# Two softmax phases of a decoder: the weighted values ahead of the second pair of row scores on TensorE

## The chip, the cores and the metric

The kernel runs on one core of a Trainium2 chip. The metric is the device time of one execution in microseconds (us); the figure for a kernel is the median of its runs. TensorE (PE in the profile, with PEld for its weight loads), VectorE (DVE), ScalarE (ACT), GpSimd (POOL) and SyncE (SP, which issues the loads and stores) each run their own queue of instructions in order, and wait for each other through semaphores.

## The reference

Two decoder layers over 32 batches of 128 tokens with 128 features. The change is in the code of the two cross-attentions (one in each layer, 16 heads of 8 features), each followed by a residual and a layer norm:

```python
q = proj(query, Wq, bq); k = proj(key, Wk, bk); v = proj(value, Wv, bv)
scores = jnp.einsum('bhqd,bhkd->bhqk', q, k) / jnp.sqrt(jnp.float32(D_K))
attn = jax.nn.softmax(scores, axis=-1)
out = jnp.einsum('bhqk,bhkd->bhqd', attn, v)
out = out.transpose(0, 2, 1, 3).reshape(B, S, H * D_K)
return jnp.einsum('bsd,ed->bse', out, Wo) + bo
# around it: x = _layernorm(x + attention(x, ctx))
```

The whole is: a linear attention, such a cross-attention, a gated feed-forward (layer 0); an attention on sines and cosines, such a cross-attention, a mixture of experts (layer 1).

## The kernel before, in words

The six parts run one after the other as phases L0a, L0x, L0f, L1a, L1x, L1f. `softmax_attention` makes L0x and L1x; both work on one batch at a time, in software-pipelined slots. Slot t of the loop `for t in STEPS` (t from -3 to 36) handles different batches at different stages, and each engine has its own hand-written order within a slot. `live(n)` is true for batches 0 to 31.

The 16 heads are four groups g of four heads. For each batch the scores are computed twice. First `row_scores` (line 321) makes the scores in bf16, with queries on the partitions, 512 columns for each group: VectorE takes the maximum over the keys (`maxima`, line 478). The maxima are transposed on TensorE (`max_turned`, line 337), copied by ScalarE (line 426), and in a later slot `scores` (lines 300 and 305) makes the scores in f32 with keys on the partitions and subtracts the maxima; ScalarE takes the exponential of each group (`exps`, line 430). One slot later `weighted` (line 345) multiplies the exponentials by the values: 16 products of f32, which the trace shows as 32 matmuls. VectorE transposes the result (`turn`, line 485).

TensorE's order in slot t before the change is:

- `scores(t)`, lines 300 and 305
- `output(t-3)`, lines 353 and 354, the output projection and the residual
- `turned(t+3)`, line 291, the transpose of a new batch
- `row_scores(t+2, (0, 1))`, line 321
- `max_turned(t+1)`, line 337
- `project(t+3)`, lines 329 to 331, the projections of the new batch
- `row_scores(t+2, (2, 3))`, line 321
- `weighted(t-1)`, line 345

VectorE's order in slot t is `turn(t-2)`, `maxima(t+2, 0)`, `maxima(t+2, 1)`, `turn_back(t-2)` (line 492), `moments(t-3)` (lines 497 to 501), `maxima(t+2, 2)`, `maxima(t+2, 3)`. ScalarE's is `norm(t-4)` (line 436), `exps(t, 0)`, the copy of the transposed batch (line 398), `exps(t, 1)`, `exps(t, 2)`, `copy_max(t+1)` (line 426), `exps(t, 3)`, and the copies of the queries, keys and values (lines 404 to 418).

Both kinds of scores share five banks of PSUM in turn, in the order of the list `turns`: the four groups of "keys" of slot t, then the four groups of "rows" of batch t+2, and so on. Whoever writes a bank waits (`bank_free`) for the reader of the group five places earlier. From that, `scores(t+1)` waits before its first matmul, among other things, for `exps(t, 3)` (group 0), `maxima(t+2, 0)` (group 1), `maxima(t+2, 1)` (group 2) and `maxima(t+2, 2)` (group 3). `row_scores(t+2, (2, 3))` waits for `exps(t, 1)` and `exps(t, 2)`. `row_scores(t+2, (0, 1))` waits for `maxima(t+1, 3)` and `exps(t, 0)`. `weighted(t-1)` waits for `exps(t-1, 3)` and for `turn(t-2)`, which empties the bank it writes.

Of the kernel before, what the change touches and what calls it, by code (L numbers as in the profile page):

```python
# [127 lines left out]
def softmax_attention(nc, name, banks, x_in, kv_in, x_out, w_qkvo, b_qkv, b_o, ident, group_rows):  # L128
# [9 lines left out]
    with ph:  # L138
# [44 lines left out]
        def live(n):  # L183
            return 0 <= n < NB
# [4 lines left out]
        def bank_of(kind, n, g):  # L189
            return pool5[place[kind, n, g] % 5][:, :]  # L190

        def bank_free(eng, kind, n, g):

            k = place[kind, n, g] - 5
            if k >= 0:
                kind, n, g = turns[k]
                eng.wait_ge(s_ex if kind == "keys" else s_mx, 4 * n + g + 1)

        @block.sync
        def _(sp):  # L200
            sp.dma_start(idn[:, :], ident).then_inc(first, 16)

            def load(n):
                if n >= 8:
                    sp.wait_ge(s_tr, n - 7)
                    sp.wait_ge(s_xb, n - 7)
                sp.dma_start(x_t[:, n % 8, :], x_in[n]).then_inc(xl[n % 8], 16)
                if n >= 4:
                    sp.wait_ge(s_pj, n - 3)
                sp.dma_start(c_t[:, n % 4, :], kv_in[n]).then_inc(cl[n % 4], 16)  # L210

            load(0)
            load(1)
            for t in STEPS:
                if live(t + 5):
                    load(t + 5)
                o = t - 3
                if live(o):
                    sp.wait_ge(s_ln, o + 1)
                    sp.dma_start(x_out[o], y_t[:, o % 4, :]).then_inc(stored[o % 4], 16)  # L220
            for k in range(4):
                sp.wait_ge(stored[k], 16 * NB // 4)
# [57 lines left out]
        @block.tensor  # L280
        def _(pe):
            pe.wait_ge(first, 16)

            def turned(a):
                pe.wait_ge(xl[a % 8], 16 * (a // 8 + 1))
                if a >= 1:
                    pe.wait_ge(s_q, a)
                    pe.wait_ge(s_k, a)
                    pe.wait_ge(s_v, a)
                    since(pe, s_mc, a - 2)  # L290
                pe.transpose(p_pj[:, 0:P], x_t[:, a % 8, :], idn[:, :]).then_inc(s_tr, 1)

            def scores(t):
                pe.wait_ge(s_qm, t + 1)
                pe.wait_ge(s_mc, t + 1)
                for g in range(4):
                    bank_free(pe, "keys", t, g)
                for g in range(4):
                    rows = slice(32 * g, 32 * g + 32)
                    pe.matmul(bank_of("keys", t, g), kT[rows, t % 4, :], qm[rows, t % 4, :, :], start=True, stop=False,  # L300
                              skip_group_check=True)
                for j in range(4):
                    for g in range(4):
                        rows = slice(32 * g, 32 * g + 32)
                        mm = pe.matmul(bank_of("keys", t, g)[:, j * P:(j + 1) * P], sel[rows, j, :], nmT[rows, t % 2, :],  # L305
                                       start=False, stop=True, skip_group_check=True)
                        if j == 3:
                            mm.then_inc(s_st, 1)

            def row_scores(m, groups):  # L310
                if groups[0] == 0:
                    pe.wait_ge(s_qm, m + 1)
                    pe.wait_ge(s_k, m + 1)
                for g in groups:
                    bank_free(pe, "rows", m, g)
                for j in range(4):
                    for g in groups:
                        rows = slice(32 * g, 32 * g + 32)
                        q_hi = qm[rows, m % 4, j, :].bitcast(BF16)[:, 1:2 * P:2]
                        k_hi = kT[rows, m % 4, :].bitcast(BF16)[:, 1:2 * P:2]  # L320
                        mm = pe.matmul(bank_of("rows", m, g)[:, j * P:(j + 1) * P], q_hi, k_hi, start=True, stop=True,  # L321
                                       skip_group_check=True)
                        if j == 3:
                            mm.then_inc(s_sq, 1)

            def project(a):
                pe.wait_ge(cl[a % 4], 16 * (a // 4 + 1))
                x, c = xT[:, a % 2, :], c_t[:, a % 4, :]
                pe.matmul(p_pj[:, P:2 * P], wq_s, x, start=True, stop=True, skip_group_check=True)
                pe.matmul(p_pj[:, 2 * P:3 * P], wk_s, c, start=True, stop=True, skip_group_check=True)  # L330
                pe.matmul(p_pj[:, 3 * P:4 * P], c, wv_s, start=True, stop=True,
                          skip_group_check=True).then_inc(s_pj, 1)

            def max_turned(w):
                pe.wait_ge(s_mx, 4 * w + 4)
                since(pe, s_mc, w)
                pe.matmul(p_pj[:, 0:P], nmax[:, w % 2, :], idn_b[:, :], start=True, stop=True,
                          skip_group_check=True).then_inc(s_mt, 1)

            def weighted(v):  # L340
                pe.wait_ge(s_ex, 4 * v + 4)
                since(pe, s_pt, v)
                for k in range(4):
                    for c in range(4):
                        mm = pe.matmul(p_pv[32 * c:32 * c + 32, k * P:(k + 1) * P], va[:, v % 6, 4 * c + k, :],
                                       probs[:, v % 2, 4 * c + k, :], start=True, stop=True)
                mm.then_inc(s_pv, 1)

            def output(o):
                pe.wait_ge(s_oT, o + 1)  # L350
                pe.wait_ge(s_xb, o + 1)
                since(pe, s_ln, o)
                pe.matmul(p_y[:, 0:P], oT[:, o % 2, :], wo_s, start=True, stop=False)
                pe.matmul(p_y[:, 0:P], idn[:, :], xb[:, o % 2, :], start=False, stop=True).then_inc(s_y, 1)

            for t in STEPS:
                a, m, w, v, o = t + 3, t + 2, t + 1, t - 1, t - 3
                if live(t):
                    scores(t)
                if live(o):  # L360
                    output(o)
                if live(a):
                    turned(a)
                if a == 0:
                    pe.wait_ge(consts, n_consts)
                    pe.wait_ge(blank, 6)
                    if biased:
                        pe.wait_ge(ready, 3)
                        pe.matmul(p_y[:, 0:P], bv_w[:, :], wo_s, start=True, stop=True).then_inc(s_bw, 1)
                    pe.wait_ge(ready, n_ready)  # L370
                if live(m):
                    row_scores(m, (0, 1))
                if live(a):
                    pe.wait_ge(s_xc, a + 1)
                if live(w):
                    max_turned(w)
                if live(a):
                    project(a)
                if live(m):
                    row_scores(m, (2, 3))  # L380
                if live(v):
                    weighted(v)

        @block.scalar
        def _(act):
# [778 lines left out]
def since(eng, sem, count):  # L1164

    if not isinstance(count, int) or count > 0:
        eng.wait_ge(sem, count)
# [810 lines left out]
```

## Time and profile before

| what | value |
|---|---|
| median of 3 runs | 1506.42 us (1506.04 to 1508.89) |
| profiled execution, its own time | 1507.13 us |
| its span, first to last instruction | 1505.3 us |
| mean granted clock of TensorE | 0.906 |
| busy share PE, PEld, DVE, ACT, POOL | 81%, 67%, 56%, 44%, 42% |
| line 321, first to last start, L0x | 221.5 to 388.5 us |
| line 321, first to last start, L1x | 1006.1 to 1173.2 us |

Times in the trace count from the first instruction. The two softmax phases take about 180 us each. A line of the timeline merges instructions of one kind that follow each other on one engine: its start, its length from the first start to the last end, and their number. A bracket gives the idle time ahead of it and what ended it. The granted clock is a share of 2.4 GHz: 1.00 is 2.4 GHz and 0.50 is 1.2 GHz.

### The profile page before, as it was taken

The numbers are of one execution on the slowest core, as the hardware profiler recorded it, in microseconds if no ns is written. First come the engines' busy times: TensorE is split into PE (matmuls) and PEld (weight loads), VectorE is DVE, ScalarE is ACT, GpSimd is POOL, SyncE is SP. The second block draws the span as 40 slices with busy tenths as digits, with TensorE's granted clock in tenths as the row PEclk, the third lists the DMA queues.
The fourth block names the chain that finished last, engine by engine and source line by source line (L and its number), as shares of the span: only waits on it lengthen the run. The fifth ranks groups of instructions, "written<-read, shape, count | busy, mean of one in ns | idle before, by whom it ended". The sixth has DMA issues, their size and how long they took to land. (4 is left out here: it accounts for less than half of the span.)

```text
span 1505.3 us, 33878 instructions
## 1 busy us (share of the span) xinstructions
PE 1212.9 (81%) x11886; PEld 1003.9 (67%) x11886; DVE 850.3 (56%) x2330; ACT 655.6 (44%) x1401; POOL 634.5 (42%) x985
## 2 busy tenths in 40 slices
PE   7999968999559999995688888859999450299966
PEld 6999956666448888874677777746666350299962
DVE  3666645777464445552999999946777450022212
ACT  3444415777423333331555665526666320144423
POOL 0212123555430000001687878623555347656553
PEclk9999977999869999998799999978999755599988
DMA  1111110111028100001000000010111161312215
GB/s 51 33 33 35 30 50 21 39 39 39 25 87 264 51 21 21 21 22 30 15 23 25 22 26 22 19 50 23 39 39 36 49 226 36 68 31 56 57 50 150
DMA packets 111483, 74.34 MB, mean 49 GB/s; under 512 B 12842, under 2 KB 107461, under 8 KB 109860
## 3 DMA queue, kind: packets, MB, share of 16 engines
q1 hardware_dynamic: 103764, 64.81, 15.5%
q0 software_dynamic: 4864, 6.08, 1.5%
q10 hardware_dynamic: 2736, 1.86, 0.5%
q8 instruction: 75, 1.23, 0.3%
q14 instruction: 44, 0.36, 0.1%
HBM read 44.37 MB, written 31.93 MB: 51 GB/s over the span
## 5 line engine op out<-in xcount | busy, mean ns | idle before, releaser
L665 PE MATMUL bank<-L1a_sn,L1a_kd 128*128 128x128 f32 x1024 | 134.2, 280 | 27.0 <-POOL L1a_kd L633 26.5
L665 PEld LDWEIGHTS bank<-L1a_sn,L1a_kd 128*128 128x128 f32 x1024 | 128.9, 194 | 35.6 <-issue 27.2
L633 POOL TENSOR_TENSOR L1a_kd<-L1a_sn,L1a_hmask 128x1024 f32<-128x1024 f32 x64 | 144.6, 2277 | 5.0 <-ACT L1a_sn L757 5.0
L1598 POOL DMA_INDIRECT pairs<-L1f_yo,L1f_xg x88 | 87.9, 998 | 65.6 <-DVE L1f_yo L1851 40.7
L478 DVE TENSOR_REDUCE L1x_nmax<-bank 128x4 bf16<-128x512 f32 x128 | 81.5, 678 | 49.1 <-PE bank L321 49.1
L478 DVE TENSOR_REDUCE L0x_nmax<-bank 128x4 bf16<-128x512 f32 x128 | 81.5, 678 | 49.0 <-PE bank L321 49.0
L1293 POOL TENSOR_TENSOR L0f_vare<-L0f_mv,L0f_eps 128x4 f32<-128x4 f32 x8 | 2.2, 277 | 251.5 <-DVE L0f_mv L1437 251.5
L735 ACT ACTIVATE L1a_probs<-bank 128x512 f32<-128x512 f32 x128 | 74.8, 597 | 71.1 <-PE bank L665 70.8
L94 PE MATMUL bank<-L0f_a_high,L0f_h_high 128*128 128x512 f32 x256 | 102.6, 401 | 3.4 <-DVE L0f_a_low L87 3.3
L94 PE MATMUL bank<-L0f_a_low,L0f_h_high 128*128 128x512 f32 x256 | 101.0, 395 | 0.0
L94 PE MATMUL bank<-L0f_a_high,L0f_h_low 128*128 128x512 f32 x256 | 101.0, 395 | 0.0
L805 DVE TENSOR_TENSOR L1a_probs<-L1a_probs,L1a_keep 128x512 f32<-128x512 f32 x64 | 90.6, 1454 | 0.8 <-ACT L1a_probs L735 0.8
L430 ACT ACTIVATE L1x_probs<-bank 128x512 f32<-128x512 f32 x128 | 73.1, 604 | 20.8 <-PE bank L305 20.7
L430 ACT ACTIVATE L0x_probs<-bank 128x512 f32<-128x512 f32 x128 | 73.1, 604 | 19.7 <-PE bank L305 19.7
L1689 PEld LDWEIGHTS bank<-L1f_w,L1f_hid 128*120 128x120 f32 x704 | 80.0, 183 | 1.0
L1689 PE MATMUL bank<-L1f_w,L1f_hid 128*120 128x128 f32 x704 | 80.6, 272 | 0.0
L1587 POOL DMA_INDIRECT slots<-L1f_xs,L1f_idx x64 | 62.4, 975 | 40.6 <-issue 40.6
L1851 DVE TENSOR_TENSOR L1f_yo<-bank,L1f_xg 120x512 f32<-120x512 f32 (+1 forms) x24 | 15.5, 647 | 105.2 <-PE bank L1689 105.2
L1665 PE MATMUL bank<-L1f_idn,L1f_xg 120*128 120x120 f32 x88 | 14.0, 284 | 73.9 <-DMA L1f_xg<-slots 73.9
L945 POOL TENSOR_TENSOR L0a_vare<-L0a_mv,L0a_eps 128x1 f32<-128x1 f32 x32 | 7.7, 242 | 152.9 <-DVE L0a_mv L1134 152.9
L1736 ACT CAST L1f_x_high<-bank 128x480 fp32r<-128x480 f32 (+1 forms) x24 | 12.6, 527 | 136.5 <-PE bank L1665 136.5
L1420 DVE SCALAR_TENSOR_TENSOR L0f_a<-bank,L0f_sh,L0f_gate 128x512 f32<-128x512 f32 x32 | 23.9, 748 | 82.8 <-PE bank L94 73.9
(342 smaller groups left out, 3480.9 us busy)
## 6 DMA issues: line engine op xcount, KB each, us to landing
slots<-L0f_void SPq DMA_DIRECT2D x4, 1340.6 KB, 17.2
L1f_xg<-slots SPq DMA_DIRECT2D x8, 670.3 KB, 5.8
pairs<-L0f_zero SPq DMA_DIRECT2D x4, 1024.0 KB, 18.9
L1f_xs<-between SPq DMA_DIRECT2D x16, 256.0 KB, 5.3
L1f_w<-in_e SPq DMA_DIRECT2D x2, 2048.0 KB, 11.8
L1f_ab<-pairs SPq DMA_DIRECT2D x16, 256.0 KB, 4.2
L0a_x<-in_x SPq DMA_DIRECT2D x32, 64.0 KB, 1.8
L0a_xr<-in_x SPq DMA_DIRECT2D x32, 64.0 KB, 1.9
```

The source lines that it names most:

```text
L94: mm = pe.matmul(out, w.bitcast(F32R), x.bitcast(F32R), start=start and k == 0, stop=stop and k == 2)
L430: act.activation(probs[:, t % 2, 4 * g:4 * g + 4, :], bank_of("keys", t, g), ACT.Exp, scale=float(DK) ** -0.5).then_inc(s_ex, 1)
L478: dve.tensor_reduce(nmax[:, m % 2, 32 * g:32 * g + 4], bank_of("rows", m, g).rearrange("p (h k) -> p h k", k=P), AX_X, ALU.max, negate=Tru ...
L633: pool.tensor_tensor(kd[:, k.buf(2), 8 * f:8 * f + 8, :], sn[:, k.buf(4), 2 + f, :].unsqueeze(1).broadcast_to([P, 8, P]), hmask[:, :].unsq ...
L665: mm = pe.matmul(p_st[g % 3][:, j * P:(j + 1) * P], kd[:, t.buf(2), h, :], sn[:, t.buf(4), h // 8, :], start=(g < 2), stop=True, skip_grou ...
L735: act.activation(probs[:, t.buf(2), 4 * g:4 * g + 4, :], p_st[g % 3][:, :], ACT.Exp, scale=float(2 * DK) ** -0.5).then_inc(s_ex, 1)
L805: dve.tensor_tensor(pr, pr, keep[:, :].unsqueeze(1).broadcast_to([P, 4, P]), ALU.mult).then_inc(s_mk, 1)
L1420: dve.scalar_tensor_tensor(a0[:, m, :], p_v[m % 2][:, :], sh[:, 1, m:m + 1], gate[:, m % 2, :], ALU.mult, ALU.mult).then_inc(s_a0, 1)
L1587: pool.indirect_dma_start(parts[2], bass.IndirectOffsetOnAxis(ap=idx[:, k, t:t + 1], axis=0), xs[:, t, k, :], None, bounds_check=E * SLOTS ...
L1598: pool.indirect_dma_start(parts[3], bass.IndirectOffsetOnAxis(ap=at, axis=0), yo[0:TS, e % 2, t, :], None, bounds_check=TOP_K * NB * P - 1 ...
L1689: mm = pe.matmul(p[6 + k % 2][0:TS, t * P:(t + 1) * P], hid[:, k % 2, f, t * TS:(t + 1) * TS], w2_s[:, e, f, :], start=(f == 0), stop=(f = ...
L1851: dve.tensor_tensor(yo[0:TS, e % 2, t0:t0 + n, :], p[6 + k % 2][0:TS, 0:n * P].rearrange("p (t d) -> p t d", d=P), xg[0:TS, e % 3, t0:t0 + ...
```

## The change

In a slot of `softmax_attention`, TensorE issues `weighted(t-1)` before `row_scores(t+2, (2, 3))` instead of after it. Nothing is added or taken away, and the other engines' queues stay as they are. It holds in both softmax phases.

```diff
@@ -376,10 +376,10 @@
                     max_turned(w)
                 if live(a):
                     project(a)
+                if live(v):
+                    weighted(v)
                 if live(m):
                     row_scores(m, (2, 3))
-                if live(v):
-                    weighted(v)
```

Here a = t+3, m = t+2 and v = t-1. The two calls are both live in slots 1 to 29 of each phase.

## Rows read from the trace of the kernel before

**Rows 1.** Busy time by engine in the middle of L0x and of L1x, with granted clock.

```profile
core 0: us, PE busy (x) PEld busy (x) DVE busy (x) ACT busy (x) POOL busy (x), PEclk, DMA share, GB/s
...
240.00:380.00 140.00, 128.26 (x2230) 90.97 (x2229) 104.97 (x261) 97.91 (x264) 71.25 (x177) 0.99 0.13 36
...
1025.00:1165.00 140.00, 128.20 (x2228) 90.72 (x2230) 104.66 (x260) 93.25 (x263) 71.43 (x177) 0.99 0.13 36
```

**Rows 2.** Waits in 240 to 380 us: total, times, longest.

```profile
DVE L0x_nmax L478 <- PE bank L321: 36.2, 28, 3.4
...
PE bank L300 <- DVE L0x_nmax L478: 7.5, 25, 0.3
...
PEld bank L321 <- ACT L0x_probs L430: 6.6, 25, 0.3
```

**Rows 3.** The same waits in 1025 to 1165 us, of L1x.

```profile
PE bank L300 <- DVE L1x_nmax L478: 7.6, 25, 0.3
```

**Rows 4.** Timeline of all engines, one slot of L0x around 305 us.

```profile
303.10 0.41 PE L321 MATMUL bank<-L0x_kT,L0x_qm 32*128 32x128 bf16 x8
303.26 1.09 ACT L430 ACTIVATE L0x_probs<-bank 128x512 f32<-128x512 f32 x2
...
303.52 1.29 DVE L478 TENSOR_REDUCE L0x_nmax<-bank 128x4 bf16<-128x512 f32 x2 [1.22 <-PE bank L321]
...
304.01 0.39 PE L331 MATMUL bank<-L0x_w,L0x_c 128*128 128x128 f32 x2
...
304.50 0.41 PE L321 MATMUL bank<-L0x_kT,L0x_qm 32*128 32x128 bf16 x8
...
304.83 0.81 PEld L345 LDWEIGHTS bank<-L0x_probs,L0x_va 128*32 128x32 f32 x32
304.83 1.08 PE L345 MATMUL bank<-L0x_probs,L0x_va 128*32 128x128 f32 x32
...
305.41 1.25 DVE L478 TENSOR_REDUCE L0x_nmax<-bank 128x4 bf16<-128x512 f32 x2
...
306.21 1.14 PE L300 MATMUL bank<-L0x_qm,L0x_kT 32*128 32x512 f32 x8 [0.30 <-DVE L0x_nmax L478]
...
308.37 0.41 PE L321 MATMUL bank<-L0x_kT,L0x_qm 32*128 32x128 bf16 x8
```

**Rows 5.** Timeline of the end of L0x: two f32 matmuls, then weighted.

```profile
395.35 0.39 PE L354 MATMUL bank<-L0x_xb,L0x_idn 128*128 128x128 f32 x2
395.66 1.08 PE L345 MATMUL bank<-L0x_probs,L0x_va 128*32 128x128 f32 x32
```

**Rows 6.** Timeline of TensorE in L1a: the same weighted products, then the next matmul.

```profile
760.41 1.08 PE L699 MATMUL bank<-L1a_probs,L1a_va 128*32 128x128 f32 x32
761.42 0.39 PE L661 MATMUL bank<-L1a_tri,L1a_idn_b 128*128 128x512 bf16 x1
```

**Rows 7.** Timeline of TensorE, start of L0x, slots -1 to 2.

```profile
234.32 0.61 PE L321 MATMUL bank<-L0x_kT,L0x_qm 32*128 32x128 bf16 x8
235.79 2.09 PE L300 MATMUL bank<-L0x_qm,L0x_kT 32*128 32x512 f32 x8 [0.87 <-DVE L0x_nmax L478]
...
241.18 0.61 PE L321 MATMUL bank<-L0x_kT,L0x_qm 32*128 32x128 bf16 x8
241.72 1.75 PE L345 MATMUL bank<-L0x_probs,L0x_va 128*32 128x128 f32 x32
243.40 1.14 PE L300 MATMUL bank<-L0x_qm,L0x_kT 32*128 32x512 f32 x8
...
246.48 0.39 PE L331 MATMUL bank<-L0x_w,L0x_c 128*128 128x128 f32 x2
```

**Rows 8.** Timeline of VectorE, start of L0x.

```profile
234.96 1.29 DVE L478 TENSOR_REDUCE L0x_nmax<-bank 128x4 bf16<-128x512 f32 x2 [0.88 <-PE bank L321]
```

**Rows 9.** Timeline of all engines, 246.6 to 248.6 us, slot 2.

```profile
248.23 0.71 PE L300 MATMUL bank<-L0x_qm,L0x_kT 32*128 32x512 f32 x4
```

**Rows 10.** Timeline of all engines, slot 29 of L0x, the last with both calls.

```profile
387.71 0.23 PE L337 MATMUL bank<-L0x_idn_b,L0x_nmax 128*128 128x128 bf16 x1
...
389.67 1.25 DVE L478 TENSOR_REDUCE L0x_nmax<-bank 128x4 bf16<-128x512 f32 x2
```

**Rows 11.** Busy time and granted clock at the end of L0x.

```profile
396.00:400.00 4.00, 2.44 (x64) 1.81 (x56) 2.15 (x10) 1.67 (x4) 2.23 (x9) 1.00 0.08 23
```

## The prediction, on record before the changed kernel ran

> **What bounds the softmax phases now.** I read four views in this order: busy time by stretch, the waits, the timeline of one slot, and the timelines of the first and last slots of a phase. The first says which engine could be the bound: in 140 us in the middle of L0x TensorE is busy 128.3 us, VectorE 105.0, ScalarE 97.9, and in L1x the same within about 0.3 us for the first two [rows 1]. So TensorE looks like the bound, and an edit that keeps it fed looks welcome. The waits correct this: in each slot TensorE stands still 0.3 us before line 300 until VectorE has finished a maximum (25 times, 7.5 us in L0x, 7.6 in L1x), and its weight loads stand 0.27 us before the second pair of row scores until ScalarE has read a bank (25 times, 6.6 us) [rows 2, 3]. An engine that waits in every slot isn't the bound alone; a loop through several engines is.
>
> The timeline of a slot shows the loop [rows 4]. A slot lasts 308.37 - 303.10 = 5.27 us. The first pair of row scores starts at 303.10; the first maximum starts 0.42 us later, at 303.52. VectorE then works without a gap through maxima 0 and 1, `turn_back` and `moments`, and starts maximum 2 at 305.41. `scores` of the next slot may start when maximum 2 has left its bank, and does at 306.21, 0.80 us after that maximum's start. From there to the next first pair is 308.37 - 306.21 = 2.16 us. The sum 0.42 + 1.89 + 0.80 + 2.16 is 5.27, the whole slot: this is the loop that sets the time. TensorE's second pair and `weighted` lie beside VectorE's 1.89 us. The second pair starts at 304.50, so its first maximum could start at 304.50 + 0.42 = 304.92, and VectorE comes to it only at 305.41: a slack of 0.49 us. `weighted`, behind it, fills TensorE's time until maximum 2 is done.
>
> **What the change moves.** No instruction is added or removed, no transfer is touched, and no queue but TensorE's is reordered. `weighted` goes ahead of the second pair. Its own waits (`exps(t-1, 3)` and `turn(t-2)`, of the slot's beginning or earlier) are long over, so it fills the 0.27 us for which TensorE waited for ScalarE. That gain isn't on the loop. The second pair gets behind all of `weighted`, and queued behind the pair are two maxima, and behind the maximum of group 2 the next `scores`.
>
> Step 1, start of `weighted`. It now follows the last projection, two f32 matmuls from 304.01. In the last slots `weighted` follows two f32 matmuls of the same shape by 0.31 us [rows 5]. So it starts at 304.32.
>
> Step 2, its length for what comes behind. Its weight loads take 0.81 us and its matmuls start 0.81 / 31 = 0.026 us apart [rows 4], so the least is 0.84 us with no cost for the change of shape. In L1a the same 32 matmuls are followed by another shape after 761.42 - 760.41 = 1.01 us [rows 6]. I take 1.01, since the two rows have the same matmuls and clock. The second pair starts at 304.32 + 1.01 = 305.33 instead of 304.50. Its bank waits ended when the two exponentials did, at 303.26 + 1.09 = 304.35 [rows 4], and cost nothing any more.
>
> Step 3, maximum 2. It starts 0.42 us later, at 305.75, against 305.41 before: 0.34 us late. VectorE, free since 305.41, waits.
>
> Step 4, the next `scores`. A maximum that VectorE starts fresh, rather than behind other work, has `scores` behind it after 235.79 - 234.96 = 0.83 us, in a slot without `weighted` that already has the new shape (second pair, maximum, scores) [rows 7, 8]; that is 0.03 more than the 0.80 of now. So a slot gets 0.37 us longer, 5.64 in place of 5.27. Everything else hangs from `scores` and shifts with it: exponentials, copies, `turn` (it comes behind maximum 3 and finds `weighted` even earlier done), POOL's work and the loads and stores, which have a longer slot for the same work.
>
> Step 5, how many. Both calls are live in slots 1 to 29.
> - Slot 29 has no projection: `weighted` can start at 387.71 + 0.31, the pair 1.01 later, at 389.03, its maximum at 389.45, before VectorE comes to it at 389.67 [rows 10]. Cost nothing.
> - Slots 3 to 28: 26 x 0.37 = 9.6 us.
> - Slot 2, where VectorE has no `moments` yet: the new path is 246.48 + 0.31 + 1.01 + 0.42 + 0.83 = 249.05 against 248.23 [rows 7, 9]: 0.8 us.
> - Slot 1, mostly at 1.2 GHz: `weighted` takes the pair's place at 241.18, the pair follows after 243.40 - 241.72 = 1.68, its maximum after 234.96 - 234.32 = 0.64, `scores` after 0.83: 244.33 against 243.40 [rows 7, 8], 0.9 us.
>
> That is 11.4 us in a phase and 22.8 in both; L1x has the same wait and the same slot. From the profiled execution's own 1507.13 us this gives 1529.9. The median of the runs is 0.7 lower than that execution, so I put the forecast between the two bases at 1529.5 us.
>
> **Bounds of the steps.** With the least of step 2 (0.84) and 0.80 in step 4, the shift is 304.32 + 0.84 + 0.42 - 305.41 = 0.17 us, 4.4 us in 26 slots and some 1.4 in slots 1 and 2: 11.6 us for both phases, 1518.7 us. If the pair must wait until the last matmul of `weighted` has ended, 1.08 us after its start [rows 4], the shift is 0.41 + 0.03 = 0.44 us, 11.4 and some 1.9: 26.7 us, 1533.8. The likeliest case's own range is 1518 to 1535.
>
> **A page's rule against the row.** The row on the change of shape: in L1a the next matmul starts at 761.42, before the last of the 32 ends at 760.41 + 1.08 = 761.49 [rows 6]. The Trainium skill, "TensorE: Matmul & The Clock Gate", Part 3, "The mechanism", says that a weight load overlaps matmuls in flight only when they are of different row groups. `weighted` fills all rows, so by that rule the pair's loads would wait for its end; the row here is against it. It is the second rival below.
>
> **The rivals.**
> - The pair waits for the end of `weighted`, the upper bound above: 1534 us. For it: the row I take is for a load of all 128 rows, the pair's loads are for 32 rows. Against: [rows 6].
> - No change: the pair's delay stays within the slack of 0.49 us. For it: the slack is real, and slot 29 has enough of it. It needs the pair to start before 304.99, so `weighted` to cost less than 0.67 us behind 304.32. Against: its weight loads alone take 0.81. Some overlap of the pair with `weighted` on the array would do it. 1507 us.
> - Faster: TensorE's own work is what bounds, the wait before line 300 being a by-product. Then the 0.27 us wait that `weighted` fills comes off every slot: 26 x 2 x 0.27 = 14 us, 1493 us. It decides if `scores` doesn't depend on maximum 2. Against: the wait put down to the maximum in all 25 slots, and the sum that closes at 5.27.
> - The clock falls. TensorE would idle from the pair's end at 305.33 + 0.41 = 305.74 to 306.58, 0.84 us of 5.64. Against: in the end of L0x it was busy 2.44 us of 4 and kept 1.00, 2.4 GHz [rows 11]. For it: at the start it stays at 1.2 GHz in slots with 0.87 us of such a wait [rows 7]. Then a slot costs the 6.86 us between the pairs at 234.32 and 241.18 and 1.68 more for `weighted`, 8.5 us: some 160 us over both phases, 1670 us.
>
> **How the numbers follow.** Likeliest case 0.73, waiting for the end 0.14, no change 0.07, faster 0.04, clock 0.02. Slower is 0.89, the same 0.07, faster 0.04, where 0.2% (3 us) is about what a measurement can tell from no change. The range 1514 to 1538 us holds the first two cases with some 4 us for what I haven't priced at each end, and leaves the others out.
>
> **What would show it.** In the changed kernel's timeline: line 345 at about 0.31 us after line 331, line 321's second start 1.01 us behind it, maximum 2 with an idle time ahead of it of about 0.3 us that the pair ends, the wait of line 300 for the maximum grown from 0.3 to about 0.8 us, a slot of 5.64 us, and the wait of line 321 for `exps` gone. The prediction is wrong if maximum 2 has no idle time ahead of it (the slack was enough), if the slot is 5.3 us or less, or if the granted clock in the middle of a phase is under 0.99.

## The result and the profile after

The changed kernel takes 1532.88 us (median of 4 runs, 1529.85 to 1538.23) against 1506.23 us for the kernel before. The ratio is 1.0179, with a 95% interval from 1.0145 to 1.0213: the change costs about 27 us. In a later comparison the ratio was 1.0163 (1.0140 to 1.0186), 1533.45 us against 1506.91. The profiled execution has a span of 1533.0 us, 27.7 more than before. In the experiments below, one run of 4060 us, of the kernel with the new order in slots 1 and 2 alone, is left out of its figures.

First the steady slot. The timeline of all engines in L0x around 303 us, after the change, answers to [rows 4]:

```profile
300.03 0.40 PE L321 MATMUL bank<-L0x_kT,L0x_qm 32*128 32x128 bf16 x8
...
300.93 0.39 PE L331 MATMUL bank<-L0x_w,L0x_c 128*128 128x128 f32 x2
...
301.25 1.08 PE L345 MATMUL bank<-L0x_probs,L0x_va 128*32 128x128 f32 x32
...
302.25 0.23 PEld L321 LDWEIGHTS bank<-L0x_kT,L0x_qm 32*128 32x128 bf16 x8 [0.20 <-ACT L0x_probs L430]
302.26 0.40 PE L321 MATMUL bank<-L0x_kT,L0x_qm 32*128 32x128 bf16 x8
...
302.69 1.29 DVE L478 TENSOR_REDUCE L0x_nmax<-bank 128x4 bf16<-128x512 f32 x2 [0.28 <-PE bank L321]
...
303.53 1.14 PE L300 MATMUL bank<-L0x_qm,L0x_kT 32*128 32x512 f32 x8 [0.87 <-DVE L0x_nmax L478]
...
305.69 0.41 PE L321 MATMUL bank<-L0x_kT,L0x_qm 32*128 32x128 bf16 x8
```

Read it from pair to pair: the second pair (302.26) comes 2.23 us after the first (300.03), where before it came 1.40 us after it. Maximum 2 starts 0.43 us later and now has an idle time of 0.28 us ahead of it, which the pair ends. `scores` follows after 0.84 us, the next first pair after 2.16. The sum is 5.66 us, against 5.27 before. The bracket at line 321's weight load names ScalarE, whose exponentials ended at 300.18 + 1.09 = 301.27, long before. So that 0.20 us isn't a wait for them. It stands behind `weighted` wherever another shape of matmul follows: it is in the 1.01 of [rows 6], and in the experiments below it is the same 0.20 behind 8, 16 or 24 matmuls, with `issue` in its bracket. What TensorE does in it isn't shown.

The waits of two stretches in the middle of the phases, 255 to 395 us and 1055 to 1195 us, answer to [rows 2, 3] (total, times, longest):

```profile
DVE L0x_nmax L478 <- PE bank L321: 37.5, 50, 1.2
...
PE bank L300 <- DVE L0x_nmax L478: 21.8, 25, 0.9
```

```profile
PE bank L300 <- DVE L1x_nmax L478: 21.8, 25, 0.9
```

VectorE waits for row scores twice in a slot instead of once (50 times against 28), and TensorE's wait before line 300 has grown from 0.3 to 0.87 us. Busy time in the same stretch, which answers to [rows 1]:

```profile
255.00:395.00 140.00, 117.17 (x2075) 83.57 (x2075) 101.91 (x249) 92.77 (x248) 69.58 (x173) 1.00 0.13 35
```

TensorE is busy 117.2 us in 140 instead of 128.3, with a granted clock of 1.00. The work and the clock are those of before, spread over longer slots.

Then the first slots of L0x, TensorE's timeline, which answers to [rows 7]:

```profile
235.21 2.09 PE L300 MATMUL bank<-L0x_qm,L0x_kT 32*128 32x512 f32 x8 [0.87 <-DVE L0x_nmax L478]
...
243.94 2.09 PE L300 MATMUL bank<-L0x_qm,L0x_kT 32*128 32x512 f32 x8 [0.87 <-DVE L0x_nmax L478]
...
249.39 1.94 PE L345 MATMUL bank<-L0x_probs,L0x_va 128*32 128x128 f32 x32
...
252.53 1.14 PE L300 MATMUL bank<-L0x_qm,L0x_kT 32*128 32x512 f32 x8 [0.87 <-DVE L0x_nmax L478]
```

Before, `scores` of slot 2 already ran at 2.4 GHz: 1.14 us for line 300 at 243.40 [rows 7]. In this execution it takes 2.09 us at 243.94, and `weighted` of slot 2 still takes 1.94. In this phase the clock rises a slot later. The busy time of that stretch (PE 3.62 us of 4) shows 0.50, 1.2 GHz:

```profile
246.00:250.00 4.00, 3.62 (x47) 2.71 (x40) 1.51 (x3) 2.21 (x6) 0.20 (x1) 0.50 0.13 37
```

From `scores` of slot 1 to that of slot 3 it is 252.53 - 235.21 = 17.3 us, against 248.23 - 235.79 = 12.4 before [rows 7, 9]: 4.9 us.

In L1x the clock does something else. It rises in slot 1, so `scores` of slot 2 takes 1.14 us, but `weighted` of slot 2 takes 1.89 us again, and the stretch around it has a granted clock of 0.57:

```profile
1035.42 2.09 PE L300 MATMUL bank<-L1x_qm,L1x_kT 32*128 32x512 f32 x8 [0.87 <-DVE L1x_nmax L478]
...
1044.14 1.14 PE L300 MATMUL bank<-L1x_qm,L1x_kT 32*128 32x512 f32 x8 [0.87 <-DVE L1x_nmax L478]
...
1048.26 1.89 PE L345 MATMUL bank<-L1x_probs,L1x_va 128*32 128x128 f32 x32
...
1051.35 1.14 PE L300 MATMUL bank<-L1x_qm,L1x_kT 32*128 32x512 f32 x8 [0.87 <-DVE L1x_nmax L478]
```

```profile
1046.00:1050.00 4.00, 3.70 (x47) 3.03 (x47) 1.51 (x3) 2.57 (x9) 0.99 (x2) 0.57 0.12 33
```

So here the clock rose on time and fell back for a while. The two slots take 1051.35 - 1035.42 = 15.9 us. Before, they took 1032.92 - 1020.21 = 12.7 us, 3.2 less:

```profile
1020.21 2.09 PE L300 MATMUL bank<-L1x_qm,L1x_kT 32*128 32x512 f32 x8 [0.87 <-DVE L1x_nmax L478]
...
1032.92 1.14 PE L300 MATMUL bank<-L1x_qm,L1x_kT 32*128 32x512 f32 x8
```

Last, the end of L0x on TensorE, slot 29, which answers to [rows 10]:

```profile
399.87 1.14 PE L300 MATMUL bank<-L0x_qm,L0x_kT 32*128 32x512 f32 x8 [0.87 <-DVE L0x_nmax L478]
...
405.14 1.14 PE L300 MATMUL bank<-L0x_qm,L0x_kT 32*128 32x512 f32 x8 [1.20 <-DVE L0x_nmax L478]
```

With no projection ahead of `weighted`, slot 29 takes 405.14 - 399.87 = 5.27 us, as before: the pair comes early enough.

From `scores` of slot 3 to that of slot 30 it is 405.14 - 252.53 = 152.6 us; before it was 390.48 - 248.23 = 142.25, the first from this line:

```profile
390.48 1.14 PE L300 MATMUL bank<-L0x_qm,L0x_kT 32*128 32x512 f32 x8 [0.72 <-DVE L0x_nmax L478]
```

So 10.4 us are lost in 26 slots, 0.40 each, and 10.3 in L1x. Steady slots 20.7 and first slots 8.1 make 28.8; the span grew by 27.7, as the rest of the kernel was about 1 us shorter in this execution.

### The profile page after: what moved, and what is told of

Its sections match the earlier page's. It is cut to its first block and busy times, and to the rows that moved or that the text cites. A ratio compares the mean times of both kernels' runs of the same rounds, so it can differ in the third digit from the quotient of the medians.

```text
span 1533.0 us, 33846 instructions
## 1 busy us (share of the span) xinstructions
PE 1211.1 (79%) x11854; PEld 1008.9 (66%) x11886; DVE 855.0 (56%) x2330; ACT 656.0 (43%) x1401; POOL 636.4 (42%) x985
## 3 DMA queue, kind: packets, MB, share of 16 engines
q10 hardware_dynamic: 2736, 1.86, 0.4%
## 5 line engine op out<-in xcount | busy, mean ns | idle before, releaser
L1736 ACT CAST L1f_x_high<-bank 128x480 fp32r<-128x480 f32 (+1 forms) x24 | 12.7, 527 | 136.7 <-PE bank L1665 136.7
```

## The experiments

Each was timed together with the kernel before; ratios have their 95% interval.

**Where in the phase the loss lies.** The new order only in slots 3 and later:

```diff
-                if live(v):
+                if live(v) and t >= 3:
                     weighted(v)
                 if live(m):
                     row_scores(m, (2, 3))
+                if live(v) and t < 3:
+                    weighted(v)
```

> Edit: the new order only from slot 3 on; slots 1 and 2 keep the old one. Theory (the loop through maximum 2 sets the slot): the steady slot is 5.67 us as in the changed kernel, 0.40 more than before, in 26 slots of each phase, 20.8 us, so about 1527 us; TensorE's clock reaches 2.4 GHz in slot 1 as before. Rival (most of the loss lies in the start of the phases): about 1510 to 1515 us.

Measured: 1528.09 us (1526.58 to 1529.28), 1.0137 (1.0122 to 1.0152), 20.4 us more than the 1507.68 of before. TensorE's timeline of the first slots:

```profile
247.83 1.14 PE L300 MATMUL bank<-L0x_qm,L0x_kT 32*128 32x512 f32 x8
...
253.49 1.14 PE L300 MATMUL bank<-L0x_qm,L0x_kT 32*128 32x512 f32 x8 [0.87 <-DVE L0x_nmax L480]
```

Slots of 5.66 to 5.67 us from slot 3 on: the theory holds, and three quarters of the loss are in the steady slots. The complement, the new order in slots 1 and 2 alone:

```diff
-                if live(v):
+                if live(v) and t < 3:
                     weighted(v)
                 if live(m):
                     row_scores(m, (2, 3))
+                if live(v) and t >= 3:
+                    weighted(v)
```

> Edit: the complement, the new order only in slots 1 and 2. Theory (these two slots cost their waits, 1.7 us in a phase, and keep TensorE at 1.2 GHz longer, 4.9 and 3.2 us in all in the two phases of the changed kernel's trace): about 1514 us, steady slots of 5.27 us. Rival (the clock's late rise has nothing to do with the order): 3.4 us over both phases, about 1509.5 us, and the clock rises in slot 1.

Measured: 1.0028 (1.0020 to 1.0037), which is 3.0 to 5.6 us, with runs from 1508.4 to 1514.9 us and a median of 1512.5, less than the 1514 expected. Its TensorE in L0x and in L1x, `scores` of slots 1, 2 and 3:

```profile
236.35 2.09 PE L300 MATMUL bank<-L0x_qm,L0x_kT 32*128 32x512 f32 x8 [0.87 <-DVE L0x_nmax L480]
...
245.08 2.09 PE L300 MATMUL bank<-L0x_qm,L0x_kT 32*128 32x512 f32 x8 [0.87 <-DVE L0x_nmax L480]
...
253.87 1.14 PE L300 MATMUL bank<-L0x_qm,L0x_kT 32*128 32x512 f32 x8 [0.87 <-DVE L0x_nmax L480]
...
1027.58 2.09 PE L300 MATMUL bank<-L1x_qm,L1x_kT 32*128 32x512 f32 x8 [0.87 <-DVE L1x_nmax L480]
1035.98 1.14 PE L300 MATMUL bank<-L1x_qm,L1x_kT 32*128 32x512 f32 x8 [0.87 <-DVE L1x_nmax L480]
1041.65 1.14 PE L300 MATMUL bank<-L1x_qm,L1x_kT 32*128 32x512 f32 x8 [0.87 <-POOL L1x_qm L241]
```

In L0x the clock rises in slot 2, and slots 1 and 2 take 17.5 us, 5.1 more than before. In L1x it rises in slot 1, and they take 14.1, against 12.7 before: 1.4 more. Both happen in one execution, which fits the spread of the runs. The timed figure lies between theory and rival: the waits alone (3.4 us) would be inside its interval, so the timing doesn't show a cost of the clock by itself. The profile shows what the clock costs where it rises late, but not why it does.

**Is there a slack, or does each product cost?** `weighted` was split, with k as its outer loop, so that 16 (or 24) of the 32 matmuls go ahead of the second pair and the rest behind it:

```diff
                 if live(v):
-                    weighted(v)
+                    weighted(v, (0, 1))        # second kernel: (0, 1, 2)
                 if live(m):
                     row_scores(m, (2, 3))
+                if live(v):
+                    weighted(v, (2, 3))        # second kernel: (3,)
```

> Edit: half of the weighted products (16 of 32 matmuls) before the second pair, half after it. Theory (slack of about 0.5 us before maximum 2 is late): the pair starts about 0.60 us after the products do, its maximum at 305.33 by the clock of the old slot, before VectorE comes to it at 305.41: steady slot 5.27 us, no cost there, some 0.4 us in slot 2 of each phase: 1507 to 1508 us. Rival (each product ahead of the pair costs its share): half of 27 us, about 1519 us. Second rival (filling TensorE's wait for the exponentials helps): under 1503 us.

Measured: 1508.30 us (1505.14 to 1511.45), 1.0008 (0.9999 to 1.0018). The slot on TensorE, and VectorE's maxima 2 and 3 of it:

```profile
300.91 1.14 PE L300 MATMUL bank<-L0x_qm,L0x_kT 32*128 32x512 f32 x8 [0.34 <-DVE L0x_nmax L482]
...
304.29 0.64 PE L346 MATMUL bank<-L0x_probs,L0x_va 128*32 128x128 f32 x16
304.86 0.40 PE L321 MATMUL bank<-L0x_kT,L0x_qm 32*128 32x128 bf16 x8
...
306.18 0.71 PE L300 MATMUL bank<-L0x_qm,L0x_kT 32*128 32x512 f32 x4 [0.34 <-DVE L0x_nmax L482]
```

```profile
305.38 1.26 DVE L482 TENSOR_REDUCE L0x_nmax<-bank 128x4 bf16<-128x512 f32 x2
```

The pair is 0.57 us behind the start of the products, and maximum 2 still has no idle time ahead of it: the slot is 5.27 us, and half the swap is free. The wait for the exponentials before the pair is gone here, without a gain, so that wait was worth nothing.

Its L1x bears on the clock. `scores` of slots 2 and 3:

```profile
1027.53 2.09 PE L300 MATMUL bank<-L1x_qm,L1x_kT 32*128 32x512 f32 x8
...
1035.58 2.09 PE L300 MATMUL bank<-L1x_qm,L1x_kT 32*128 32x512 f32 x8
```

TensorE is still at 1.2 GHz in both, and neither has a wait ahead of it. So the clock can rise two slots late without the 0.87 us of idle time in slots 1 and 2.

> Edit: three quarters of the weighted products (24 of 32 matmuls) before the second pair. Theory: the pair starts 0.80 us after the products do, its maximum is 0.13 us late, with 0.03 to 0.06 for the fresh start: slot 5.43 to 5.46 us, 8 to 10 us in the steady slots and some 2 to 3 in the first two, about 1517 us. Rival (each product costs its share): three quarters of 27 us, about 1526 us.

Measured: 1518.10 us (1516.78 to 1520.33), 1.0077 (1.0064 to 1.0090), 10.4 us more.

```profile
249.56 1.14 PE L300 MATMUL bank<-L0x_qm,L0x_kT 32*128 32x512 f32 x8 [0.51 <-DVE L0x_nmax L482]
...
255.01 1.14 PE L300 MATMUL bank<-L0x_qm,L0x_kT 32*128 32x512 f32 x8 [0.51 <-DVE L0x_nmax L482]
```

Slots of 5.45 us. With 0, 16, 24 and 32 matmuls ahead the slot is 5.27, 5.27, 5.45 and 5.66 us: flat up to the slack, 0.18 us more for the eight matmuls that use up its rest, and 0.21 us for the last eight, which is 8 x 0.026 [rows 4]. A cost for each product is refuted.

**Is it VectorE's stretch that made the slack?** On VectorE, the transposition back and the moments go ahead of the four maxima, into the idle time of 1.22 us before the first. TensorE's order is the old one:

```diff
                 if live(v):
                     turn(v)
-                if live(m):
-                    maxima(m, 0)
-                    maxima(m, 1)
-                if live(v):
                     turn_back(v)
                 if live(o):
                     moments(o)
                 if live(m):
-                    maxima(m, 2)
-                    maxima(m, 3)
+                    for g in range(4):
+                        maxima(m, g)
```

> Edit: TensorE's order as before the change; on VectorE the transposition back and the moments go ahead of all four maxima, into VectorE's idle time before the first, so that the four maxima follow each other. Theory (the loop runs through VectorE's 1.89 us between maximum 0 and maximum 2): that stretch shrinks to about 1.3 us, the first maximum is some 0.1 us late, then the end of the weighted products on TensorE is the next bound, slot about 4.9 to 5.0 us instead of 5.27, 27 slots in two phases, 15 to 20 us less: 1488 to 1493 us. Rival (TensorE's own work is the bound already): 1506 us.

Measured: 1487.00 us (1485.56 to 1488.00), 0.9869 (0.9852 to 0.9885), 20 us less than before. TensorE's first slots, then VectorE's maxima and the weight loads of the second pair around 305 us:

```profile
246.90 1.08 PE L345 MATMUL bank<-L0x_probs,L0x_va 128*32 128x128 f32 x32
247.91 1.14 PE L300 MATMUL bank<-L0x_qm,L0x_kT 32*128 32x512 f32 x8
...
252.81 1.14 PE L300 MATMUL bank<-L0x_qm,L0x_kT 32*128 32x512 f32 x8
```

```profile
304.43 2.65 DVE L478 TENSOR_REDUCE L0x_nmax<-bank 128x4 bf16<-128x512 f32 x4
...
305.34 0.26 PEld L321 LDWEIGHTS bank<-L0x_kT,L0x_qm 32*128 32x128 bf16 x8 [0.24 <-ACT L0x_probs L430]
```

The slot is 4.90 us. `scores` has no wait for a maximum any more and follows `weighted` after 1.01 us. TensorE still isn't the bound alone: it stands 0.24 us ahead of the second pair, which comes at 305.34, behind exponentials that end at 304.13 + 1.09 = 305.22. So by this trace the next loop runs through TensorE and ScalarE; no experiment here tests it. The same VectorE order with the swapped TensorE order:

> Edit: the same VectorE order with the changed TensorE order (weighted products ahead of the second pair). Theory: now the loop runs through TensorE's work between the two pairs of row scores and does not contain VectorE's other work: slot 5.66 us as in the changed kernel, 1530 to 1533 us, so here the same swap costs 38 to 45 us, against 27 before: the slack that the swap had to use up is gone. Rival (the swap costs a fixed amount, whatever VectorE's order): 1515 to 1520 us.

Measured: 1531.71 us (1526.92 to 1535.07), 1.0153 (1.0128 to 1.0177).

```profile
300.03 0.41 PE L321 MATMUL bank<-L0x_kT,L0x_qm 32*128 32x128 bf16 x8
...
302.70 1.29 DVE L478 TENSOR_REDUCE L0x_nmax<-bank 128x4 bf16<-128x512 f32 x2 [0.68 <-PE bank L321]
...
305.69 0.41 PE L321 MATMUL bank<-L0x_kT,L0x_qm 32*128 32x128 bf16 x8
```

The slot is 5.66 us again, exactly that of the changed kernel; VectorE only idles longer ahead of maximum 2 (0.68 us in place of 0.28). So the better VectorE order is worth 20 us with one TensorE order and nothing with the other, and the same swap costs 1531.71 - 1487.00 = 44.7 us here. And a quarter of the products ahead, where TensorE still waits for the exponentials:

```diff
+                if live(v):
+                    weighted(v, (0,))
                 if live(m):
                     row_scores(m, (2, 3))
                 if live(v):
-                    weighted(v)
+                    weighted(v, (1, 2, 3))
```

> Edit: VectorE's new order, and a quarter of the weighted products (8 of 32 matmuls) ahead of the second pair, where TensorE waits for the exponentials. Theory: the pair starts some 0.2 us later than with none ahead; with no slack left on VectorE, maximum 2 is as much later and the slot is about 0.1 us longer than with VectorE's new order alone, 1494 to 1498 us. Rival (TensorE is the bound by now, and filling its wait of 0.27 us pays): 1480 to 1485 us.

Measured: 1491.89 us (1490.83 to 1492.91), 0.9898 (0.9881 to 0.9914).

```profile
248.31 1.14 PE L300 MATMUL bank<-L0x_qm,L0x_kT 32*128 32x512 f32 x8
...
253.33 1.14 PE L300 MATMUL bank<-L0x_qm,L0x_kT 32*128 32x512 f32 x8
...
302.60 1.29 DVE L482 TENSOR_REDUCE L0x_nmax<-bank 128x4 bf16<-128x512 f32 x2 [0.30 <-PE bank L321]
```

Slots of 5.02 us, 5 us more in all than without it, a little better than the 1494 to 1498 expected. The pair now starts 0.68 us after the last projection (301.49 to 302.17), against 0.46 without the eight matmuls ahead. Maximum 2 has an idle time again, 0.30 us, and `scores` starts 0.84 us behind it, at 303.44. So filling TensorE's wait loses here too, and by the same loop as before: it makes maximum 2 late.

**Does the idle time in the first slots hold the clock down?** Two f32 matmuls of the identity by itself, into a bank that nothing reads at that time, were added where TensorE stands 0.87 us; they are extra work and no part of the result.

```diff
+            def fill(n):
+                for k in range(n):
+                    pe.matmul(p_y[:, 0:P], idn[:, :], idn[:, :], start=True, stop=True)
...
                 if live(m):
                     row_scores(m, (2, 3))
+                if -1 <= t <= 2:            # second kernel, old order: -3 <= t <= 0
+                    fill(2)
```

> Edit: the changed kernel with two more f32 matmuls (identity by identity, into a bank that nothing reads yet) behind the second pair in slots -1 to 2, where TensorE stands 0.87 us for VectorE. Nothing of the result uses them. Theory (in slots 1 and 2 the new order leaves TensorE idle, and that keeps it at 1.2 GHz for about a slot longer): TensorE has no idle time there, the clock rises in slot 1 or earlier, and 3 to 8 us of the 27 come back: 1524 to 1530 us. Rival (when the clock rises has nothing to do with these waits): no gain, 1532 us, or up to 1 us more for the matmuls.

Measured: 1530.25 us (1524.18 to 1530.45), 1.0142 (1.0120 to 1.0164). The changed kernel beside it:

> The changed kernel again, beside the two with more matmuls: 1530 to 1536 us by every theory; its spread from run to run shows how much the moment at which the clock rises moves it.

Measured: 1533.45 us (1527.10 to 1533.95). The medians differ by 3.2 us towards the theory, but the ratios' intervals overlap, and in this execution of the changed kernel the clock rose in slot 1 of L0x with the 0.88 us idle, just as with the extra matmuls. Its `scores` of slots 1, 2 and 3:

```profile
235.74 2.09 PE L300 MATMUL bank<-L0x_qm,L0x_kT 32*128 32x512 f32 x8 [0.87 <-DVE L0x_nmax L478]
...
244.26 1.14 PE L300 MATMUL bank<-L0x_qm,L0x_kT 32*128 32x512 f32 x8 [0.88 <-DVE L0x_nmax L478]
...
249.93 1.14 PE L300 MATMUL bank<-L0x_qm,L0x_kT 32*128 32x512 f32 x8 [0.87 <-POOL L0x_qm L241]
```

That is 14.2 us, 1.75 more than before. In its L1x the clock fell back in slot 2, as in the first profile (`weighted` takes 1.83 us at 1046.93, and the two slots 15.9 us); with the extra matmuls it didn't, and they took 14.4 us. Inconclusive. The same matmuls in the kernel with VectorE's new order:

> Edit: TensorE's old order with VectorE's new order, and two such matmuls behind the second pair in slots -3 to 0. Theory: TensorE's clock rises one or two slots earlier, and each slot at 2.4 GHz instead of 1.2 takes some 2 us less, so 2 to 8 us less than without them: 1479 to 1485 us. Rival (the clock doesn't depend on these gaps): 1487 us.

Measured: 1480.68 us (1479.60 to 1485.13), 0.9829 (0.9809 to 0.9850), the fastest version tried. Line 300 runs at 2.4 GHz from slot 1 on (1.14 us at 236.31), a slot earlier than in any other profile here of L0x:

```profile
230.55 2.09 PE L300 MATMUL bank<-L0x_qm,L0x_kT 32*128 32x512 f32 x8
...
236.31 1.14 PE L300 MATMUL bank<-L0x_qm,L0x_kT 32*128 32x512 f32 x8 [0.23 <-DVE L0x_nmax L484]
```

It was timed in another comparison than the version without the matmuls (0.9869, from 0.9852 up); the intervals only just don't meet at 0.985. The two profiled executions are 2.6 us apart, and by `scores` of slot 3 of L0x 2.2 of them are there (245.74 against 247.91). In L1x the clock rose in slot 1 in both.

## Why the prediction was right, and where it was short

The forecast was 1529.5 us, with 1514 to 1538 as its range; 1532.9 was measured. Of the 27 us that the change costs, its sum had 22.8. The time alone doesn't tell the forecast from its rival "the pair waits for the end of `weighted`", which was put at 1534 us; the trace does, below.

- The loop through VectorE's maximum 2: right. It is in the waits of both phases, and the split products show its slack as a flat stretch with a corner. The rival "faster, TensorE bounds" fell with the half split (the wait filled, nothing gained), the rival "no change" with the slot of 5.66 us.
- Step 1, 0.31 us from the projection to `weighted`: measured 0.32 (300.93 to 301.25).
- Step 2, 1.01 us for `weighted`: measured 1.01 (301.25 to 302.26). The row from another phase with the same 32 matmuls [rows 6] was the right one. The pair's first load starts at 302.25, and by the profile the last of the 32 ends at 301.25 + 1.08 = 302.33. So the price of the rival, 1.08, is refuted. Its mechanism is not quite: the profile models the ends of matmuls, and a wait for a true end some 0.08 us earlier would look the same, and would give the same 0.20 us behind 8, 16, 24 or 32 matmuls. The rule of the Trainium skill ("TensorE: Matmul & The Clock Gate", Part 3, "The mechanism"), that a weight load overlaps matmuls in flight only when their row groups differ, would put the load behind the end; the same section also lets a load go ahead into a background weight buffer. By the modelled ends the trace doesn't bear the rule out: line 330's loads start at 300.60, while line 329's matmuls, on all rows too, end at 300.43 + 0.44 = 300.87.
- Steps 3 and 4: the idle time ahead of maximum 2 is 0.28 us ("about 0.3"), the wait of line 300 0.87 us ("about 0.8"), the slot 5.66 us where 5.64 was said. The sum over the steady slots was 19.2 us for both phases and measured 20.7: 0.40 us a slot in place of 0.37, from a hundredth each in three terms.
- Step 5, slot 29 costs nothing: right, 5.27 us. Slots 1 and 2 were mis-sized: 1.7 us a phase was said, and in the profile of the changed kernel they cost 4.9 and 3.2 us. The step took the clock to rise in slot 1 as before and to stay up; the rival on the clock priced only the middle of a phase, where it held. In L0x TensorE stayed at 1.2 GHz into slot 2, and in L1x it fell back to it in slot 2. Where the clock rose in slot 1 and stayed, the step was close: 1.75 us in L0x of the repeated run, 1.4 in L1x of the kernel with the new order in slots 1 and 2 alone.

That the total came within 4 us is partly luck. In the profiled execution the steady slots and the first slots together were 6.2 us dearer than said; the rest of the kernel was about 1 us shorter, and that execution is 1.9 us above the median.

Open: what makes the clock rise in slot 1 in one execution and in slot 2 in the next, or fall back. That the added idle time is the cause is not shown. For it, the extra matmuls went the expected way, by 3 us of medians with overlapping intervals in one kernel, and by an earlier rise in L0x in the other. Against it, the half split stayed at 1.2 GHz through slot 2 of L1x with no wait ahead of `scores`.

## What to carry to other kernels

TensorE was busy 92% of the time here and waited a little in every slot, and it was part of a loop, not the bound. When you see that, follow the loop from engine to engine until the terms add up to the slot. Ask of a moved block not whether it fills a wait, but how long the thing it now stands in front of can be late before the loop feels it; here moving it was free up to that slack and cost its own length beyond. The same loop shows where the gain is: taking VectorE's other work out from between its maxima gave 20 us, but only with the TensorE order that feeds it early.

## What the runs showed of the hardware

- The weighted products of 32 matmuls cost what is behind them 1.01 us at 2.4 GHz, whether the next matmul uses all rows (L1a) or a group of 32 (the pair), and 1.86 us at 1.2 GHz ahead of the pair (240.60 to 242.46). In the 1.01 is an empty stretch of weight loads of 0.20 us, which the profile lays once at ScalarE, long done, and else at `issue`.
- The granted clock at the start of a phase isn't the same from one execution to the next with the same instructions: it rose in slot 2 of L0x in one profile of the changed kernel and in slot 1 in another, and in L1x of both it fell back in slot 2. The changed kernel's runs spread over 1527 to 1538 us, where those of the kernel before lie within 1504 to 1509.5; how much of that is the clock isn't shown.
